# Three edge passes of a graph network on one core: some row fetches by SyncE and ScalarE, message and sums on TensorE, a sort with its fillers at the end

## The chip, the cores and the metric

The kernel runs on one core of a Trainium2 chip. The metric is the device time of one execution in microseconds (us), lower is better. Three runs of the kernel before gave 7622.03, 7620.18 and 7621.42 us, median 7621.42 us.

## The reference, cut to what matters

12500 nodes with 64 features each, 200000 edges with a source and a destination. Four layers one after the other, each on a layer-normed and rectified copy `h` of `x`, each added to `x`:

```python
h = relu(layernorm(x)); x = x + relational(h)          # mean over edges of per-relation products
h = relu(layernorm(x)); x = x + pna(h)                 # h + relu(batchnorm(linear(mean, max, min, std)))
h = relu(layernorm(x)); x = x + segment_sum(h[dst], src)
h = relu(layernorm(x))
m = relu(h[src] + edge_attr @ We.T + be)
x = x + relu((h + segment_sum(m, dst)) @ W1.T + b1) @ W2.T + b2
```

In the last three layers every edge needs one row (64 floats, 256 bytes) of the table of `h`, which is in HBM. The second and fourth layers take the row of the source for each edge in order of destination, the third the row of the destination in order of source.

## The kernel before, in words

**Edges.** The edges are padded to 128 x 1568. A partition (a lane) holds 1568 edges that follow each other in the sorted order; a column is one edge of each of the 128 lanes. Four columns are a group, and there are 392 groups in a pass.

**First part (lines 198 to 960).** VectorE sorts all edges by source. `sort_keys` (line 423 on) is a bitonic sort of 128 lanes of 2048 places, 1568 of them keys and the rest a large filler. It begins with ten stages within a lane: stage b does one `mirrored` exchange (lines 427, 428) and b exchanges at a `distance` (lines 405, 406), each exchange a minimum and a maximum over half of 2048 places. Later come `flip` (line 435, a multiplication by the sign of the lane), transposes, and swaps of partitions by DMA. The sorted table goes to HBM (line 548), and GpSimd waits for it before it fetches from it (line 582). VectorE is the only engine at work in most of that.

**Relational layer** (`relational`, from line 1034) and `norm` (line 981), which writes the table `htab[0]`.

**The three edge passes**, `pna_edges` (line 1285), `sum_edges` (line 1686), `gine_edges` (line 1823). All have this form. GpSimd issues one indirect DMA for each column (lines 1308, 1706, 1850), 1568 in a pass, each fetching 128 rows into `G`, a ring of four groups. The indices come from `win`, a small ring that VectorE fills with a copy for each group (lines 1329, 1716, 1883). A loop body (`pipeline`, line 75) is four groups. When a group's rows have landed, the other engines work on it:

- first pass: ScalarE squares and negates (lines 1317, 1319), VectorE does two running operations a column, a sum and a maximum that restart where the destination changes (lines 1341, 1345), SyncE stores the result to `r1` (line 1361).
- second pass: VectorE does one running sum a column (line 1727), SyncE stores (line 1741).
- third pass: SyncE loads edge attributes (line 1919), TensorE multiplies them by `We` into PSUM (line 1864), VectorE adds the gathered rows to PSUM's content (line 1891), ScalarE applies relu (line 1874), VectorE does the running sums (line 1903), SyncE stores (line 1929).

GpSimd takes up a new group when `win` is ready and the group four before has been consumed. After each pass `carry_over` (line 1239) joins the lanes, and a barrier between blocks follows each stage.

**Node stages.** `pna_nodes` (line 1368) fetches, with 98 indirect DMAs of GpSimd that are written out one by one (line 1437), the last edge of each node, and works in 14 chunks of 7 node columns. Per node column: two transposes and two products on TensorE (lines 1614, 1615, 1622), one copy by ScalarE (line 1654), three operations by VectorE (lines 1480, 1486, 1492). Per chunk VectorE also adds up the results and their squares for the batch norm (`add_up` line 1500, `add_up_squares` line 1507). When GpSimd has issued its fetches it adds `H` to `X` in one operation (line 1440). After the batch statistics, VectorE and GpSimd scale, add and norm seven wide blocks of 14 node columns (lines 1443, 1446, 1567 to 1602), with squares on ScalarE (line 1680). The next table goes out (line 1428). `add_sums` (line 1747) and `gine_nodes` (line 1936) are the node stages after the other passes; line 1773 is the fetch of the first of these, written out one by one too.

Two places say what a sentence can't:

```python
                            pool.wait_ge(win_ready, n + 1)                     # 1304
                            wait(pool, max_done, (n - PAR) * GRP + GRP)        # 1305
                            for k in range(GRP):
                                pool.indirect_dma_start(...)                   # 1308
...
                        pool.tensor_tensor(X[:, :, :], X[:, :, :], H[:, :, :], ALU.add)   # 1440
```

## Time and profile before

| | us |
|---|---|
| median of three runs | 7621.42 |
| the profiled execution, its own time | 7633.11 |
| its span in the profile | 7631.4 |
| GpSimd (POOL) busy | 5294.5 (69%) |
| VectorE (DVE) busy | 3246.0 (43%) |
| TensorE (PE) busy | 1252.6 (16%) |
| ScalarE (ACT) busy | 808.1 (11%) |

The profiled execution took 1.7 us more than its span, and 11.7 us more than the median of the runs. POOL's busy time counts the indirect DMA instructions that it issues. The profile's page cuts the span in 40 slices of 190.8 us; DVE is the busy engine in slices 1 to 3 (the sort), POOL in slices 6 to 40. The granted clock of TensorE is 0.50 of full speed (1.2 GHz) in most of the edge passes.

### The profile page before, as it was taken

The page shows a single profiled execution, that of the slowest core. Times are in us where ns is not written, and L with a number is a line of the kernel's source. Part 1 is how long each engine was busy: PE and PEld are TensorE (multiplying, and loading weights), DVE is VectorE, ACT ScalarE, POOL GpSimd, SP SyncE. Part 2 cuts the span into 40 slices and gives each one's busy share as a digit, 9 for nine tenths or more (in the row PEclk, how much of TensorE's full clock was granted, in tenths as well). Part 3 has the DMA queues.
Part 4 walks back from the last instruction along what each step waited for, and adds up shares of the span by engine and source line. Part 5 has one row for each costly group of instructions (what it writes and reads, how often), then busy time and mean ns, then how long its engine had stood idle before and what let it go on. Part 6 is the DMA issues. An engine that isn't in the chain of part 4 may idle for free. (4 is left out here: it accounts for less than half of the span.)

```text
span 7631.4 us, 63044 instructions
## 1 busy us (share of the span) xinstructions
PE 1252.6 (16%) x5607; PEld 1012.9 (13%) x5607; DVE 3246.0 (43%) x9592; ACT 808.1 (11%) x2433; POOL 5294.5 (69%) x5630
## 2 busy tenths in 40 slices
PE   0000830000000000410000000000033333333336
PEld 0000410000000000410000000000033333333334
DVE  9986764444444444562222222222333333333332
ACT  0000741111111111210000000000000000000001
POOL 5106657777777777647777777777677777777776
PEclk9995975555555555755555555555555555555555
DMA  1002013333333333312222222222122222222221
GB/s 47 6 17 65 0 59 128 127 128 129 127 127 127 129 128 127 97 35 52 52 52 52 52 52 52 52 52 52 46 65 65 65 65 65 65 65 65 65 65 45
DMA packets 368646, 547.60 MB, mean 72 GB/s; under 512 B 116283, under 2 KB 218555, under 8 KB 367486
## 3 DMA queue, kind: packets, MB, share of 16 engines
q1 hardware_dynamic: 200320, 361.07, 12.6%
q0 software_dynamic: 168000, 184.57, 12.3%
q10 hardware_dynamic: 288, 1.57, 0.1%
q14 instruction: 29, 0.24, 0.0%
q8 instruction: 9, 0.15, 0.0%
HBM read 217.10 MB, written 326.54 MB: 71 GB/s over the span
## 5 line engine op out<-in xcount | busy, mean ns | idle before, releaser
L1308 POOL DMA_INDIRECT G<-htab,win x1568 | 1530.6, 976 | 523.2 <-issue 343.5
L1706 POOL DMA_INDIRECT G<-htab,win x1568 | 1492.6, 952 | 508.1 <-issue 475.7
L1850 POOL DMA_INDIRECT G<-htab,win x1568 | 1495.1, 953 | 478.5 <-issue 400.8
L1864 PE MATMUL bank<-We,attr 33*128 33x64 f32 x3136 | 764.3, 422 | 1350.1 <-DMA attr<-attrT 1348.7
L1864 PEld LDWEIGHTS bank<-We,attr 33*128 33x128 f32 x3136 | 696.9, 325 | 1417.5 <-issue 752.5
L1242 PE MATMUL bank<-ident,Wo 128*128 128x128 f32 (+1 forms) x4 | 1.4, 414 | 4116.1 <-PEq L1299 2059.0
L1891 DVE TENSOR_TENSOR D<-G,bank 128x256 f32<-128x256 f32 x392 | 165.0, 421 | 1185.4 <-DMA G<-htab,win 1180.8
L1716 DVE COPY win<-row_src 128x4 int32 (+1 forms) x396 | 67.7, 172 | 1265.8 <-DMA G<-htab,win 1265.8
L1341 DVE SCALAR_TENSOR_TENSOR Wo<-Wo,gate_dst,G 128x128 f32<-128x128 f32 x1568 | 543.9, 347 | 19.3
L1242 PEld LDWEIGHTS bank<-ident,Wo 128*128 128x128 f32 (+1 forms) x4 | 0.6, 167 | 4116.9 <-issue 4116.9
L1345 DVE SCALAR_TENSOR_TENSOR Wo<-Wo,gate_max,G 128x128 f32<-128x128 f32 x1568 | 538.6, 344 | 0.1
L1727 DVE SCALAR_TENSOR_TENSOR Wo<-Wo,gate_src,G 128x64 f32<-128x64 f32 x1568 | 447.9, 286 | 193.3 <-DVE Wo L1727 23.6
L1329 DVE COPY win<-row_dst 128x4 int32 (+1 forms) x396 | 67.5, 171 | 1068.2 <-ACT G L1319 1068.2
L1903 DVE SCALAR_TENSOR_TENSOR Wo<-Wo,gate_dst,D 128x64 f32<-128x64 f32 x1568 | 447.5, 285 | 167.3 <-DVE Wo L1903 26.9
L582 POOL DMA_INDIRECT HY<-src_blocks,src_blk_i x98 | 117.1, 1195 | 386.5 <-DMA src_blocks<-HY 356.9
L1874 ACT ACTIVATE D<-D 128x256 f32<-128x256 f32 x392 | 163.3, 417 | 1816.9 <-DVE D L1891 1816.9
L1317 ACT ACTIVATE G<-G 128x256 f32<-128x256 f32 x392 | 163.1, 416 | 1742.8 <-DMA G<-htab,win 1742.8
L1255 ACT ACTIVATE lasts<-bank 64x128 f32<-64x128 f32 (+1 forms) x3 | 0.9, 308 | 2001.7 <-PE bank L1244 2001.7
L1140 ACT ACTIVATE prod<-bank,C 128x64 f32<-128x64 f32 x882 | 193.2, 320 | 51.2 <-PE bank L1120 51.0
L405 DVE TENSOR_TENSOR Z<-Z 128x1024 f32<-128x1024 f32 x156 | 191.1, 1225 | 5.3
L1120 PE MATMUL bank<-w,hT 128*128 128x384 bf16 x882 | 192.5, 328 | 0.0
L406 DVE TENSOR_TENSOR Z<-Z 128x1024 f32<-128x1024 f32 x156 | 189.9, 1218 | 0.0
(330 smaller groups left out, 2740.2 us busy)
## 6 DMA issues: line engine op xcount, KB each, us to landing
r<-Wo SPq DMA_DIRECT2D x392, 512.0 KB, 2.8
r<-Wo SPq DMA_DIRECT2D x784, 128.0 KB, 1.8
G<-htab,win POOLq DMA_INDIRECT x4704, 2.5
attr<-attrT SPq DMA_DIRECT2D x392, 64.0 KB, 1.9
X<-x SPq DMA_DIRECT2D x1, 3136.0 KB, 10.9
htab<-HY SPq DMA_DIRECT2D x2, 1568.0 KB, 5.2
htab<-HY SPq DMA_DIRECT2D x7, 448.0 KB, 2.4
htab<-HY SPq DMA_DIRECT2D x14, 224.0 KB, 2.0
```

The source lines that it names most:

```text
L405: step(dve.tensor_tensor(outs[0], ins[0], ins[1], ALU.min))
L406: step(dve.tensor_tensor(outs[1], ins[0], ins[1], ALU.max))
L1120: mm = pe.matmul(bank[3 * k + c][:, 0:384], left, right[:, cols], start=q == 0, stop=q == 3)
L1140: act.activation(prod[:, b, k, r, :], bank[3 * k + c][:, o:o + F], ACT.Copy, scale=C[:, bass.ds(m, 1), r:r + 1].rearrange("p a r -> p (a r ...
L1308: pool.indirect_dma_start(G[:, g, k, F:2 * F], None, htab[0], bass.IndirectOffsetOnAxis(win[:, g, k:k + 1], 0)).then_inc(gathered[g], 16)
L1341: dve.scalar_tensor_tensor(Wo[:, b, k, 0:2 * F], before[:, 0:2 * F], by_dst["gate"][:, t], G[:, g, k, F:3 * F], ALU.mult, ALU.add).then_in ...
L1345: dve.scalar_tensor_tensor(Wo[:, b, k, 2 * F:4 * F], before[:, 2 * F:4 * F], gate_max[:, t], G[:, g, k, 0:2 * F], ALU.add, ALU.max).then_i ...
L1706: pool.indirect_dma_start(G[:, g, k, :], None, htab[1], bass.IndirectOffsetOnAxis(win[:, g, k:k + 1], 0)).then_inc(gathered[g], 16)
L1727: dve.scalar_tensor_tensor(Wo[:, b, k, :], before, by_src["gate"][:, bass.ds(n * GRP + k, 1)], G[:, g, k, :], ALU.mult, ALU.add).then_inc( ...
L1850: pool.indirect_dma_start(G[:, g, k, :], None, htab[2], bass.IndirectOffsetOnAxis(win[:, g, k:k + 1], 0)).then_inc(gathered[g], 16)
L1864: mm = pe.matmul(bank[b][:, k * F:k * F + F], attr[:, b, k * P:k * P + P], We[:, :], start=True, stop=True)
L1903: dve.scalar_tensor_tensor(Wo[:, b, k, :], before, by_dst["gate"][:, bass.ds(n * GRP + k, 1)], D[:, b, k, :], ALU.mult, ALU.add).then_inc( ...
```

## The change

- In each pass POOL's instructions are written out one by one for all 392 groups instead of in a loop. They take the index straight from the row table `by_dst["row"]` or `by_src["row"]`; `win`, its copies and the wait for them are gone. The ring of `G` has seven groups instead of four, the store ring `Wo` four instead of two. The other engines' loop body is 28 groups (14 bodies) instead of four.
- In groups 8, 18 and 27 of each body, POOL fetches three columns and not four. The fourth column's 128 rows are fetched by single-row DMAs: lanes below `by_sp` (60, 56 and 44 in the three passes) by SyncE, the others (68, 72, 84) by ScalarE, into a tile `GR`. Each engine loads a few indices at a time into registers from `ids` and issues one DMA a row. The rows of one such column are issued during the 9 or 10 groups before the one that needs them; in the first six groups of a pass, also those of the first such column. That makes 42 columns a pass. The list `ids` is built at the start of a pass: three copies by VectorE, a transpose on TensorE, a copy by ScalarE, a store to HBM and two loads by SyncE.
- Third pass: TensorE also adds the fetched rows into PSUM with a product by the identity (and starts each bank with a product of zeros); VectorE takes relu from PSUM in one `tensor_scalar`; ScalarE's relu is gone.
- `pna_nodes`: `add_up` and `add_up_squares` become products with `ones` on TensorE, accumulated in two PSUM banks. The variance, squares and roots of the next chunk come later in the order, and the transposes of a chunk's first column after the product of the last one before. `X + H` moves to VectorE, to the end of `norm`. GpSimd's scaling of `Y` goes to VectorE; the sums of squares go to ScalarE, one node column at a time with an accumulated output; ScalarE also norms 8 of each 14 node columns.
- Sort: keys aren't multiplied by a sign first, all fillers are at the end of the lanes, and the exchanges of the first ten stages leave out blocks that hold only fillers; one `flip(0)` follows.
- Semaphores of `carry_over` and of the node stages are shared between uses.

```diff
+RING = 7
+SENT = 4
+AHEAD = 4
+PASSES = {"max": {"unroll": 28, "at": (8, 18, 27), "by_sp": 60},
+          "sum": {"unroll": 28, "at": (8, 18, 27), "by_sp": 56},
+          "attr": {"unroll": 28, "at": (8, 18, 27), "by_sp": 44}}
...
+    def share(self, i, g, lanes):
+        j = next(k for k, last in enumerate(self.at) if last >= g)
+        first = self.at[j - 1] + 1 if j else 0
+        length = self.at[j] - first + 1
+        k, quads = g - first, lanes // 4
+        todo = []
+        if isinstance(i, int) and i == 0 and j == 0 and k < length - 3:
+            todo.append((0, 0, 4 * (k * quads // (length - 3)), 4 * ((k + 1) * quads // (length - 3))))
+        if not (isinstance(i, int) and i * self.m + j + 1 == self.n):
+            todo.append((i * self.m + j + 1, (j + 1) % self.m,
+                         4 * (k * quads // length), 4 * ((k + 1) * quads // length)))
+        return todo
...
-            swaps, final = ((0, 5), (1, 6), (0, 5)), 1
+            swaps, final = ((1, 5), (0, 6), (1, 5)), 0
...
+                def filled(t, w):
+                    return t[:, 0:-(-TILES // w) * w]
...
                 for b in range(10):
                     mirrored(1 << b)
                     for d in range(b - 1, -1, -1):
-                        distance(2 << d)
+                        filled_distance(2 << d)
+                flip(0)
...
+                    for h in parts:
+                        step(dve.tensor_tensor(X[:, h, :], X[:, h, :], H[:, h, :], ALU.add))
...
+        def fetch_rows(eng, regs, table, ids, q, apart, i, g, GR, cols, landed):
+            lanes, lane_0 = (apart.by_sp, 0) if q == 0 else (apart.by_act, apart.by_sp)
+            for number, j, lo, hi in apart.share(i, g, lanes):
+                if hi > lo:
+                    eng.load(regs[0:hi - lo], ids[q:q + 1, bass.ds(number * lanes + lo, hi - lo)])
+                    for e in range(lo, hi):
+                        node = eng.snap(regs[e - lo], min_val=0, max_val=NPAD - 1)
+                        eng.dma_start(GR[lane_0 + e:lane_0 + e + 1, j, cols], table[bass.ds(node, 1), :]
+                                      ).then_inc(landed[j], 16)
...
-                        pipeline(pool, gather)
+                        for n in range(GROUPS):
+                            g, r = n % U, n % RING
+                            wait(pool, max_done, (n - RING) * GRP + GRP)
+                            for k in range(apart.columns(g)):
+                                t = n * GRP + k
                                 pool.indirect_dma_start(
-                                    G[:, g, k, F:2 * F], None, htab[0],
-                                    bass.IndirectOffsetOnAxis(win[:, g, k:k + 1], 0)).then_inc(gathered[g], 16)
+                                    G[:, r, k, own], None, htab[0],
+                                    bass.IndirectOffsetOnAxis(by_dst["row"][:, t:t + 1], 0)).then_inc(gathered[r], 16)
...
-                        pool.tensor_tensor(X[:, :, :], X[:, :, :], H[:, :, :], ALU.add).then_inc(residual, 1)
-                        pool.wait_ge(bn, BN_STEPS)
-                        for k in range(1, WIDES):
-                            pool.tensor_tensor(Y[:, wide(k), :], Y[:, wide(k), :], wide_nodes(fac2), ALU.mult
...
+                        def add_up(c):
...
+                            pe.matmul(bank[4][:, 0:CH * F], ones[:, :], Y[:, nodes(c), :].rearrange("p a f -> p (a f)"),
+                                      start=c == 0, stop=c == NCH - 1).then_inc(summed, 1)
...
+                        def spread(k):
+                            act.wait_ge(means_in, k + 1)
+                            for a in range(k * WIDE, k * WIDE + WIDE):
+                                wait(act, spreads, a - 1)
+                                act.activation(junk[:, a % 2, :], X[:, a, :], ACT.Square, bias=col["mean"][:, a:a + 1],
+                                               scale=-1.0, accum_out=col["t1"][:, a:a + 1]).then_inc(spreads, 1)
...
+                        def rows(k):
+                            act.wait_ge(turned, k + 1)
+                            for a in range(k * WIDE, k * WIDE + BY_ACT):
+                                last = act.activation(H[:, a, :], X[:, a, :], ACT.Relu, bias=col["t0"][:, a:a + 1],
+                                                      scale=col["rstd"][:, a:a + 1])
...
+                            pe.matmul(bank[b][:, 0:GRP * F], nil[:, 0:P], nil[:, :], start=True, stop=False)
...
+                            mm = pe.matmul(bank[b][:, 0:k * F], ident[:, :],
+                                           G[:, r, 0:k, :].rearrange("p k f -> p (k f)"), start=False, stop=j is None)
...
-                        def message(i, g):
-                            n, b = i * PAR + g, g % 2
-                            act.wait_ge(x_done, n + 1)
-                            act.activation(D[:, b, :, :], D[:, b, :, :], ACT.Relu).then_inc(d_done, 1)
...
+                            dve.tensor_scalar(D[:, b, :, :], bank[g % AHEAD][:, 0:GRP * F].rearrange("p (k f) -> p k f", f=F),
+                                              0.0, None, ALU.max).then_inc(x_done, 1)
```

## Rows read from the trace of the kernel before

**Rows 1.** The page: busy tenths in 40 slices of the span, POOL and DVE.

```profile
DVE  9986764444444444562222222222333333333332
...
POOL 5106657777777777647777777777677777777776
```

**Rows 2.** POOL's gathers in the three passes: ns min/median/max, start times, idle before them.

```profile
L1308 POOL DMA_INDIRECT G<-htab,win x1568: 951/955/1272, 1076.4 to 3083.3; - x196
...
L1706 POOL DMA_INDIRECT G<-htab,win x1568: 947/952/1009, 3368.7 to 5337.9; - x196
...
L1850 POOL DMA_INDIRECT G<-htab,win x1568: 947/952/1012, 5494.3 to 7466.0; - x196
```

**Rows 3.** The page's costliest groups: busy, mean ns, idle before and what ended it.

```profile
L1308 POOL DMA_INDIRECT G<-htab,win x1568 | 1530.6, 976 | 523.2 <-issue 343.5
L1706 POOL DMA_INDIRECT G<-htab,win x1568 | 1492.6, 952 | 508.1 <-issue 475.7
L1850 POOL DMA_INDIRECT G<-htab,win x1568 | 1495.1, 953 | 478.5 <-issue 400.8
```

**Rows 4.** Line 1773, POOL's fetches written out one by one: the group, and single ones in time order.

```profile
L1773 POOL DMA_INDIRECT R<-r,out_end_i x98: 947/952/1402, 5356.4 to 5482.2; - x98
...
  issue: 29.6, 97
...
5357.66 0.96 POOL L1773 DMA_INDIRECT R<-r,out_end_i  x1 [0.30 <-issue]
5358.93 0.95 POOL L1773 DMA_INDIRECT R<-r,out_end_i  x1 [0.30 <-issue]
```

**Rows 5.** DMAs issued by SyncE's queue: one-row DMAs (line 563), and a store with a register address.

```profile
L563 SPq DMA_DIRECT2D Z<-w x3: 252/253/429, 694.9 to 695.7; - x3
...
694.94 1.02 SPq L563 DMA_DIRECT2D Z<-w  x3
...
L1741 SPq DMA_DIRECT2D r<-Wo x392: 332/332/344, 3376.4 to 5341.8; - x196
L1741 SPq FUSED_REGOPS  x384: 37/37/37, 3397.2 to 5322.4; - x192
L1741 SPq MOVE r<-Wo x384: 29/29/29, 3397.2 to 5322.5; - x192
...
r<-Wo SPq DMA_DIRECT2D x784, 128.0 KB, 1.8
```

**Rows 6.** ScalarE in the first pass, from the page.

```profile
L1317 ACT ACTIVATE G<-G 128x256 f32<-128x256 f32 x392 | 163.1, 416 | 1742.8 <-DMA G<-htab,win 1742.8
```

**Rows 7.** Busy time by engine, clock, DMA share and GB/s of a stretch; queues in 5000 to 5130 us.

```profile
1076.00:3103.00 2027.00, 2.45 (x8) 1.61 (x8) 928.40 (x3534) 283.24 (x785) 1532.71 (x1570) 0.50 0.39 127
...
q0 software_dynamic: 3324, 3.41, 13.6%
q1 hardware_dynamic: 3744, 3.41, 7.5%
```

**Rows 8.** The sort in time order: an exchange; the wait of POOL for the table it makes.

```profile
199.58 1.23 DVE L405 TENSOR_TENSOR Z<-Z 128x1024 f32<-128x1024 f32 x1
200.72 1.22 DVE L406 TENSOR_TENSOR Z<-Z 128x1024 f32<-128x1024 f32 x1
201.97 1.22 DVE L405 TENSOR_TENSOR Z<-Z 128x1024 f32<-128x1024 f32 x1
...
L435 DVE TENSOR_SCALAR Z<-Z,lane_sign x9: 1285/1286/1289, 221.1 to 493.0; 128x2048 f32<-128x2048 f32 x9
...
POOL HY L582 <- DMA src_blocks<-HY: 356.9, 1, 356.9
```

**Rows 9.** The node stage after the first pass: a stretch's busy times (PE, PEld, DVE, ACT, POOL), then operations.

```profile
3103.00:3245.00 142.00, 89.23 (x454) 82.14 (x455) 81.62 (x274) 44.94 (x107) 99.97 (x99) 0.79 0.32 93
...
3243.11 13.42 POOL L1440 TENSOR_TENSOR X<-X,HY 128x6272 f32<-128x6272 f32 x1
...
3244.12 12.90 DVE L1500 TENSOR_TENSOR S<-S,HY 128x448 f32<-128x448 f32 x1
...
L1507 DVE TENSOR_TENSOR S<-S,Z x14: 612/615/624, 3145.7 to 3299.7; 128x448 f32<-128x448 f32 x14
...
L2019 PE MATMUL bank<-aT,W 64*64 64x512 f32 x28 | 27.1, 1069 | 2.8 <-ACT aT L2039 2.7
```

**Rows 10.** The end of that node stage, in time order.

```profile
3305.86 1.09 DVE L1567 TENSOR_TENSOR HY<-HY,fac 128x896 f32<-128x896 f32 x1
...
3322.71 2.91 DVE L1578 TENSOR_TENSOR HY<-X,col_mean 128x896 f32<-128x896 f32 x1
...
3345.82 1.08 DVE L1573 SCALAR_TENSOR_TENSOR X<-HY,X 128x896 f32<-128x896 f32 x1
...
3351.54 1.08 DVE L1573 SCALAR_TENSOR_TENSOR X<-HY,X 128x896 f32<-128x896 f32 x1
...
3363.72 1.09 DVE L1592 SCALAR_TENSOR_TENSOR HY<-HY,col_rstd 128x896 f32<-128x896 f32 x1
...
3367.81 0.34 DVE L1716 COPY win<-row_src 128x4 int32<-128x4 int32 x4
3368.74 0.99 POOL L1706 DMA_INDIRECT G<-htab,win  x1 [30.50 <-DVE win L1716]
```

**Rows 11.** ScalarE on nine tiles of 64 elements in a row.

```profile
902.30 1.97 ACT L1140 ACTIVATE prod<-bank,C 128x64 f32<-128x64 f32 x9 [0.86 <-PE bank L1120]
```

**Rows 12.** The end of `norm` before the first pass, in time order; median landing of its DMA.

```profile
1066.10 3.43 DVE L1011 SCALAR_TENSOR_TENSOR HY<-HY,col_rstd 128x3136 f32<-128x3136 f32 x1
...
1075.47 0.31 DVE L1329 COPY win<-row_dst 128x4 int32<-128x4 int32 x4
1076.38 0.97 POOL L1308 DMA_INDIRECT G<-htab,win  x1 [45.69 <-DVE win L1329]
...
htab<-HY SPq DMA_DIRECT2D x2, 1568.0 KB, 5.2
```

**Rows 13.** TensorE and VectorE in the third pass, from the page.

```profile
L1864 PE MATMUL bank<-We,attr 33*128 33x64 f32 x3136 | 764.3, 422 | 1350.1 <-DMA attr<-attrT 1348.7
L1891 DVE TENSOR_TENSOR D<-G,bank 128x256 f32<-128x256 f32 x392 | 165.0, 421 | 1185.4 <-DMA G<-htab,win 1180.8
L1903 DVE SCALAR_TENSOR_TENSOR Wo<-Wo,gate_dst,D 128x64 f32<-128x64 f32 x1568 | 447.5, 285 | 167.3 <-DVE Wo L1903 26.9
```

More of the change, by code:

```diff
@@ L60 @@
 BIG = 1e30
-BN_STEPS = 13
+BN_STEPS = 14
 def wait(eng, s, value):
@@ L282, in split @@
                         seen()
-                    for o in (by_dst, by_src):
-                        step(dve.memset(o["row"][:, TILES:TILES + BODY], 0))
                     dve.wait_ge(ldi, 4 * 16)
@@ L1321, in _, with square_and_negate @@
-                        pipeline(act, parts)
+                        list_ids(act, apart, side_i, turn)
+                        regs = [act.alloc_register(f"max_act{j}") for j in range(16)]
+                        def square_and_negate(a, last):
+                            square = act.activation(a[..., 2 * F:3 * F], a[..., own], ACT.Square)
+                            negate = act.activation(a[..., 0:F], a[..., own], ACT.Copy, scale=-1.0)
+                            if last:
+                                square.then_inc(parts_done, 1)
+                                negate.then_inc(parts_done, 1)
@@ new lines, in rows @@
+                        def rows(k):
[3 more added lines that the diff above has]
+                                                      scale=col["rstd"][:, a:a + 1])
+                            last.then_inc(normed_act, 1)
+                        spread(0)
+                        for k in range(1, WIDES):
+                            spread(k)
+                            rows(k - 1)
@@ L1690, in sum_edges @@
+                        rows(WIDES - 1)
+        def sum_edges():
+            apart = edge_sum
+            turn, base, copies, _ = before["sum"]
+            U = apart.unroll
+            sum_done, sent = sem("se_sum"), sems("se_sent", SENT)
+            own = slice(0, F)
             with ExitStack() as st:
@@ L1708, in _ @@
-                        pipeline(pool, gather)
+                        for n in range(GROUPS):
+                            g, r = n % U, n % RING
+                            wait(pool, sum_done, (n - RING) * GRP + GRP + 1)
+                            for k in range(apart.columns(g)):
+                                t = n * GRP + k
+                                pool.indirect_dma_start(
+                                    G[:, r, k, :], None, htab[1],
+                                    bass.IndirectOffsetOnAxis(by_src["row"][:, t:t + 1], 0)).then_inc(gathered[r], 16)
@@ new lines, in _, with rows @@
+                    @block.tensor
+                    def _(pe):
+                        turn_list(pe, apart, side_f, turn, copies)
+                    @block.scalar
+                    def _(act):
+                        list_ids(act, apart, side_i, turn)
+                        regs = [act.alloc_register(f"sum_act{j}") for j in range(32)]
+                        act.wait_ge(side_in, turn * 32 + 32)
+                        def rows(i, g):
+                            wait(act, sum_done, apart.free(i, g) * GRP + 1)
+                            act.sem_inc(act_passed, 1)
+                            fetch_rows(act, regs, htab[1], ids, 1, apart, i, g, GR, own, rows_act_2)
+                        pipeline(act, U, rows)
@@ L1875, in _, with rows @@
-                        pipeline(act, message)
+                        list_ids(act, apart, side_i, turn)
+                        regs = [act.alloc_register(f"attr_act{j}") for j in range(16)]
+                        def rows(i, g):
+                            if isinstance(i, int) and i == 0 and g == 0:
+                                act.wait_ge(side_in, turn * 32 + 32)
+                            wait(act, x_done, apart.free(i, g))
+                            act.sem_inc(act_passed, 1)
+                            fetch_rows(act, regs, htab[2], ids, 1, apart, i, g, GR, own, rows_act)
@@ L1929, in store @@
                             sp.dma_start(out_v[:, bass.ds(n * GRP, GRP), :], Wo[:, b, :, :]).then_inc(sent[b], 16)
[L1930 to L1933 removed]
+                            if isinstance(i, int) and i == 0 and g == 0:
+                                sp.wait_ge(side_in, turn * 32 + 32)
+                            fetch_rows(sp, regs, htab[2], ids, 0, apart, i, g, GR, own, rows_sp)
+                        pipeline(sp, U, load, nothing, nothing, store)
+                        for b in range(SENT):
+                            sp.wait_ge(sent[b], GROUPS // SENT * 16)
+                carry_over(r3, F, Wo[:, SENT - 1, GRP - 1, :], by_dst)
         def gine_nodes():
```

526 lines of the change are left out of this document (290 added, 236 removed).

## The prediction

> **What bounds the kernel now.** I read the busy tenths first [rows 1]: DVE is full only in the sort, and in the edge passes every engine has room but POOL, which stays at 7 tenths without ever being full. The groups of POOL's gathers say why it can't be fuller. One gather is busy for 0.95 us, and between two there is 0.30 us of "issue", in which POOL waits for nothing that the profile shows [rows 2, 3]. From first to last start I get 2006.9, 1969.2 and 1971.7 us over 1567 steps: 1.2807, 1.2567 and 1.2583 us a gather. Idle time per gather is the same in all three passes when the first start is taken out ((523.2 - 45.7)/1567 = 0.305, (508.1 - 30.5)/1567 = 0.305, 478.5/1568 = 0.305) [rows 2, 3, 10, 12]. So the waits for `win` and for the ring cost nothing; they lie inside those 0.30 us. What makes the first pass longer is its gathers (976 against 952 ns). POOL alone sets 5948 of the 7631 us, by the number of gathers.
>
> **Gathers taken from POOL.** 42 a pass: 42 x (1.2807 + 1.2567 + 1.2583) = **-159.4 us**. Writing them out must not slow them. Line 1773 is such code: 98 gathers, 0.95 us each and 0.30 between, the start-to-start time of an undisturbed one still 1.26 to 1.27 [rows 4]. The deeper ring by itself: nothing, as no ring wait is outside the 0.30. The excess of pass 1 comes with VectorE's operations, which stay; I keep it (if it went: another 24 ns x 1526 = -37).
>
> **Do SyncE and ScalarE keep up?** That is the step that decides. A loop body of 28 groups has 109 gathers: 139.6, 137.0 and 137.2 us of POOL. ScalarE has 3 x 68, 72, 84 = 204, 216, 252 rows in it, and in pass 1 two activations a group (0.416 + 0.399, x28 = 23 us) [rows 6]. The nearest row for one row's DMA is line 563, three one-row DMAs in 1.02 us: 0.34 each; a register address adds 0.037 + 0.029 [rows 5]: 0.41. Ends: 0.252 + 0.066 = 0.32, and 0.429 + 0.043 + 0.066 = 0.54 if each took what the third took. No row shows a register load. Below, it costs a register operation (0.04 us); above, a DMA's round trip, as the store that lands after 1.8 us [rows 5]; I take 0.5 us for the 7 to 9 registers, since it moves a few words and starts no DMA: 0.06 to 0.07 a row. All in, p = 0.48 (ends 0.33 and 0.8). ScalarE needs 204 x 0.48 + 23 = 121, 104 and 121 us a body: inside POOL's, with 16 us to spare. SyncE has 180 rows and 28 stores of 0.40 in pass 1: 98 us. So after the start the fetches are **covered: 0**. If p grows, ScalarE becomes the bound at 137.2/252 = 0.544 in pass 3 and (139.6 - 23)/204 = 0.572 in pass 1, and beyond both each pass pair costs 14 x (456p - 253.8) us.
>
> The Trainium skill, Runtime: NRT & Kernel Launch, section Instruction fetch mechanics, says that a register load costs about 200 ns a register even in bulk (it speaks of loads from HBM). By it p would be 0.61; no row here shows one, and the rival below prices it.
>
> **The start of a pass.** In the first six groups two columns' rows are issued: 19 on ScalarE in pass 1, 9.1 + 0.8 us a group against POOL's 5.1, so it falls behind by 29 us, and some 6 us more for the list (two DMA landings and four small steps). Behind its wait for the list stand the square and negation, and for them VectorE. The ring lets POOL run 7 groups ahead, 36 us, of which 10 are a group's own fetch, landing and sums: stall 9 us. In pass 3 the first column comes 25 us late, within the ring. **+9** (0 to +40).
>
> **Sort.** An exchange takes 2.39 us start to start for 2 x 1024 places [rows 8]; DVE's time grows by (1.09 - 0.615)/448 = 1.06 ns a place between 448 and 896 [rows 9, 10]. Stage blocks of 4, 8, 16, 32 places leave out 480 of 2048 in 10 + 9 + 8 + 7 exchanges; of 64, 448 in 6; of 128, 384 in 5; of 256, 256 in 4; 21952 places in all: -23. The added flip: +1.3 [rows 8]. VectorE alone sets this stage (POOL waits 357 us for its table [rows 8]): **-21.5**.
>
> **Node stage after pass 1.** POOL's addition of H to X takes 13.42 us and meanwhile a VectorE operation that needs 0.61 takes 12.90 [rows 9]; it delays the chunk loop after the gathers are done. Gone: **-12.3**. The same addition on VectorE at the end of `norm` is two operations of 3.43 us, beside the table's DMA of 5.2 us [rows 12]: **+1.7**. The 26 or so `add_up` operations go, 0.61 us each (bound -17), and 28 products of 448 columns come, at most 1.069 x 448/512 = 0.94 us each (bound +26) [rows 9]. Neither engine fills this loop (89 and 82 of 142 us [rows 9]) and the new order at a chunk's edge pulls the other way: **0**. Last part: from 3305.86 to 3364.81 = 59 us now, with VectorE operations of 2.9 us beside POOL's and of 1.09 without [rows 10]. An undisturbed block takes 5.72 us now [rows 10]; after the change a block has four full operations, two of 6/14 and three small: 6.0 us, x7 = 42. ScalarE has 22 operations of 0.22 us [rows 11], 4.8 + 0.3 us a block, so it stays beside; its last ones trail by 5 us: 47, **-12** (0 if an accumulating activation takes twice that).
>
> **Small.** POOL needs no copy at each pass start, 0.9 us x 3 [rows 10, 12]: **-2.7** (the third start taken as the two others). In pass 3 TensorE gets a product of zeros and one or two by the identity, 1 to 1.4 us a group beside 4 x 0.42 now, of 4.9 [rows 13]; VectorE keeps one operation like the one of 0.42. The wait for rows stands ahead of the next group's products in TensorE's order, and the ring covers it. 0.
>
> **Sum:** -159.4 - 21.5 - 12.3 + 1.7 - 12 - 2.7 + 9 = **-197**. The profiled execution was 7633.1 us: 7436. The runs' median lies 11.7 us lower, 7621.4: **7424 us**. With the bounds (-37, -17, -9; +31, +26, +12) all at once this case alone spans 7361 to 7493; most of it lies in 7380 to 7470.
>
> **Rivals.**
> - *ScalarE slightly bound*, p of 0.55 to 0.585: gives back 14 x (252 x 0.565 - 137.2) = 73 us at 0.565, up to 180. Some 7500. For it: the third of line 563 took 0.429. Against: the other two took 0.252 [rows 5]. 0.10.
> - *Slower: the register loads.* Place: ScalarE's queue in passes 1 and 3, POOL waiting for its ring behind it. It decides from p = 0.587, where 14 x (456p - 253.8) eats the 197 us. With 0.20 us a register, p = 0.61: +341, and 7765 us. For it: the bounds reach it, and no row shows a load. Against: a register operation takes 0.04. The skill's rule above is this rival. 0.10.
> - *One DMA engine as the bound.* Now a queue-1 packet takes 0.075 x 16 x 130/3744 = 0.042 us [rows 7], so a row with its semaphore takes 0.083, and 384 rows a body 32 us if one engine did them all: 23% beside the 39% of pass 1 [rows 7]. At 0.25 us a row it would be over 100% in pass 1: +100 to +180, about 7560. The skill, DMA: Bandwidth & Descriptors, section Why a DMA increments its semaphore by 16 and not by 1, says that a DMA of one partition runs on one engine, the lowest-numbered; no view of before shows engines singly. With it, 0.06, I count stalls of POOL's straight code over far longer stretches than line 1773's 98, one landing time (2 us) per 98 gathers being +93.
> - *The change doesn't do what it says*: POOL's gathers get slower by 2.7% as many small DMAs compete, and the other edits come to nothing. About 7620. 0.03.
> - Below 7380, most side gains at their bounds: 0.03.
>
> **The numbers.** Forecast 0.68. The range leaves out the slower rival, most of the last and a bit of the two between: 7380 to 7565. A measurement of this kernel tells 0.2% (15 us) from no change. Faster 0.68 + 0.10 + 0.06 + 0.03 = 0.87, same 0.03, slower 0.10.
>
> **What would show it.** Right: 1526 gathers a pass at 0.95 + 0.30, first to last start 1953, 1916 and 1919 us plus the start; ScalarE's DMA start-to-start near 0.4 us with idle stretches before the next group; DVE's operations in the node stage never above 1.1; 12.90 gone. Wrong: POOL's idle ended by VectorE or TensorE all through pass 3 and pass 1, with ScalarE's issues end to end; gathers longer than 0.98; landing of gathers well over 2.5 us.

## The result, and the profile after

Four runs of the changed kernel have a median of 7411.7 us (7411.1 to 7418.2), against 7620.8 us for the kernel before on the same chip (7619.9 to 7622.0): ratio 0.9726, 95% interval 0.9712 to 0.974, **2.7% faster**. The forecast was 7424 us, range 7380 to 7565. The profiled execution has a span of 7409.5 us, 221.9 less than the 7631.4 of before.

Page of the changed kernel, the busy tenths and the costliest groups that answer to [rows 1, 3, 13]:

```profile
DVE  9986764444444444542222222222333333333332
...
POOL 5206657777777777737777777777777777777776
...
L1439 POOL DMA_INDIRECT G<-htab,row_dst x1526 | 1480.7, 970 | 530.2 <-issue 421.7
L1870 POOL DMA_INDIRECT G<-htab,row_src x1526 | 1452.7, 952 | 554.3 <-issue 464.7
L2034 POOL DMA_INDIRECT G<-htab,row_dst x1526 | 1453.6, 953 | 465.3 <-issue 465.0
...
L1489 DVE SCALAR_TENSOR_TENSOR Wo<-Wo,gate_dst,G 128x128 f32<-128x128 f32 x1526 | 530.4, 348 | 1097.8 <-DMA r<-Wo 804.3
...
L2088 DVE TENSOR_SCALAR D<-bank 128x256 f32<-128x256 f32 x392 | 166.5, 425 | 1194.3 <-PE bank L2054 1085.6
```

The picture is the old one with fewer gathers: POOL at 7 tenths, 1526 gathers a pass, and a busy time and pause that have not moved (953 and 465.0/1525 = 0.305 us in pass 3; 0.305 before). New is the wait of VectorE in pass 1, 804.3 us for a store (`DMA r<-Wo`): the stores come late.

The same gathers by their start times (ns min/median/max, first and last start in us), against [rows 2]:

```profile
L1439 POOL DMA_INDIRECT G<-htab,row_dst x1526: 949/955/1523, 1056.8 to 3019.7; - x191
...
L1870 POOL DMA_INDIRECT G<-htab,row_src x1526: 947/952/1017, 3256.9 to 5173.9; - x191
...
L2034 POOL DMA_INDIRECT G<-htab,row_dst x1526: 947/952/1019, 5328.2 to 7246.0; - x191
```

These starts cut both spans into the same stages (us):

| stage | before | after | change | forecast |
|---|---|---|---|---|
| start to first gather | 1076.4 | 1056.8 | -19.6 | -20.7 |
| the three passes, first to last start | 5947.8 | 5797.7 | -150.1 | -150.4 |
| to the first gather of pass 2 (node stage) | 285.4 | 237.2 | -48.2 | -25.2 |
| to the first gather of pass 3 | 156.4 | 154.3 | -2.1 | -0.9 |
| after the last gather | 165.4 | 163.5 | -1.9 | 0 |

The gathers and the front of the program came as forecast. The node stage gave 23 us more than forecast, and inside it two errors of opposite sign lie on top of each other: its chunk loop (first fetch to the last of the batchnorm's small operations) went from 202.6 to 157.2 us where I had -12.3, and its last part (from there to the first gather of pass 2) from 63.1 to 62.1 where I had -12.9 with the copies. The stretches of the loop, before and after (busy us of PE, PEld, DVE, ACT, POOL, mean granted clock, DMA share, GB/s):

```profile
3103.00:3305.00 202.00, 118.60 (x592) 108.70 (x592) 124.59 (x377) 59.16 (x141) 111.50 (x99) 0.78 0.23 66
```

```profile
3037.60:3194.80 157.20, 118.73 (x646) 97.26 (x646) 96.94 (x352) 59.26 (x141) 100.73 (x98) 0.92 0.28 85
```

TensorE does 54 instructions more in the same busy time (56 for the 28 products, each float32 product being two instructions in this trace, and two fewer at the loop's end), since its mean granted clock is 0.92 and not 0.78. Both are means over pieces at 1.2 and at 2.4 GHz. In the changed kernel the second half of the loop (3115 to 3195 us) has a granted clock of 1.00, in the kernel before (3200 to 3305 us) 0.77.

The issuing of rows in pass 1, SyncE's queue in time order:

```profile
2002.06 0.38 SPq L1510 DMA_DIRECT2D r<-Wo  x1
2004.30 3.22 SPq L1412 DMA_DIRECT2D GR<-htab  x8
2008.02 0.38 SPq L1510 DMA_DIRECT2D r<-Wo  x1
2009.41 1.54 SPq L1412 DMA_DIRECT2D GR<-htab  x4
2011.45 0.38 SPq L1510 DMA_DIRECT2D r<-Wo  x1
...
SPq L1507 <- DVE Wo L1489: 16.7, 7, 5.4
```

A row takes 0.40 us, as priced. But between a store and the first row lie 1.0 to 1.9 us, and 0.5 before the next store: 5.96 us a group with 8 rows, 3.43 with 4. A body has 17 of the one and 11 of the other: 17 x 5.96 + 11 x 3.43 = 139.1 us, against 1962.9/14 = 140.2 of POOL. SyncE has next to no room in pass 1: the last line says that it waits for VectorE 16.7 us in the whole pass, 1.2 a body.

### The profile page after: what moved, and what is told of

It reads as the page before. It is cut to its first block and busy times, and to the rows that moved or that the text cites. A ratio compares the mean times of both kernels' runs of the same rounds, so it can differ in the third digit from the quotient of the medians.

```text
span 7409.5 us, 108935 instructions
## 1 busy us (share of the span) xinstructions
PE 1804.3 (24%) x6924; PEld 1276.0 (17%) x6924; DVE 3015.9 (41%) x8399; ACT 699.6 (9%) x2374; POOL 5135.0 (69%) x5491
## 3 DMA queue, kind: packets, MB, share of 16 engines
q0 software_dynamic: 163968, 180.43, 10.6%
## 5 line engine op out<-in xcount | busy, mean ns | idle before, releaser
L1439 POOL DMA_INDIRECT G<-htab,row_dst x1526 | 1480.7, 970 | 530.2 <-issue 421.7
L1870 POOL DMA_INDIRECT G<-htab,row_src x1526 | 1452.7, 952 | 554.3 <-issue 464.7
L2034 POOL DMA_INDIRECT G<-htab,row_dst x1526 | 1453.6, 953 | 465.3 <-issue 465.0
L1489 DVE SCALAR_TENSOR_TENSOR Wo<-Wo,gate_dst,G 128x128 f32<-128x128 f32 x1526 | 530.4, 348 | 1097.8 <-DMA r<-Wo 804.3
L2088 DVE TENSOR_SCALAR D<-bank 128x256 f32<-128x256 f32 x392 | 166.5, 425 | 1194.3 <-PE bank L2054 1085.6
L2054 PE MATMUL bank<-G,ident 128*128 128x256 f32 (+1 forms) x784 | 469.6, 702 | 538.3 <-DMA G<-htab,row_dst 538.1
L2054 PEld LDWEIGHTS bank<-G,ident 128*128 128x128 f32 x784 | 196.2, 311 | 609.3 <-DMA G<-htab,row_dst 605.3
L456 DVE TENSOR_TENSOR Z<-Z 128x1024 f32<-128x1024 f32 (+3 forms) x156 | 181.3, 1162 | 5.3
L457 DVE TENSOR_TENSOR Z<-Z 128x1024 f32<-128x1024 f32 (+3 forms) x156 | 180.4, 1156 | 0.0
L2048 PE MATMUL bank<-nil 128*128 128x256 bf16 x392 | 163.1, 416 | 55.5 <-DMA attr<-attrT 54.5
```

What stands on the lines that cost most here:

```text
L456: step(dve.tensor_tensor(outs[0], ins[0], ins[1], ALU.min))
L1439: pool.indirect_dma_start(G[:, r, k, own], None, htab[0], bass.IndirectOffsetOnAxis(by_dst["row"][:, t:t + 1], 0)).then_inc(gathered[r], 16)
L1489: dve.scalar_tensor_tensor(Wo[:, b, k, 0:2 * F], before_it[:, 0:2 * F], by_dst["gate"][:, t], row[:, F:3 * F], ALU.mult, ALU.add).then_inc ...
L1870: pool.indirect_dma_start(G[:, r, k, :], None, htab[1], bass.IndirectOffsetOnAxis(by_src["row"][:, t:t + 1], 0)).then_inc(gathered[r], 16)
L2034: pool.indirect_dma_start(G[:, r, k, :], None, htab[2], bass.IndirectOffsetOnAxis(by_dst["row"][:, t:t + 1], 0)).then_inc(gathered[r], 16)
L2054: mm = pe.matmul(bank[b][:, 0:k * F], ident[:, :], G[:, r, 0:k, :].rearrange("p k f -> p (k f)"), start=False, stop=j is None)
```

## The experiments

**1. Nothing fetched in rows.** POOL gathers all columns; unrolled code, ring and all other edits stay.

```diff
 def which(self, g):
-    return self.at.index(g) if g in self.at else None
+    return None
...
 def columns(self, g):
-    return GRP - (g in self.at)
+    return GRP
...
 def share(self, i, g, lanes):
+    return []
```

> The changed kernel with all 42 columns a pass given back to POOL: the lists are still made, but no row is fetched by SyncE or ScalarE; nothing of the computation is left out. Theory (the fetches are covered, so each gather off POOL is worth its start-to-start time): first to last gather start grows by 42 x 1.257 = 53 us in passes 2 and 3 and by about 44 in pass 1, +150 us, 7562. VectorE's waits for stores in pass 1 (804 us) all but vanish. Rival (the unrolled code, the deeper ring or the other edits made the gain): less than +75, under 7490.

Measured: 7565.75 us, ratio 0.9929 (0.9913 to 0.9946), 154 us over the changed kernel. POOL's gathers in that kernel:

```profile
L1440 POOL DMA_INDIRECT G<-htab,row_dst x1568: 951/955/1117, 1055.5 to 3064.8; - x196
...
L1871 POOL DMA_INDIRECT G<-htab,row_src x1568: 947/952/1013, 3303.1 to 5272.4; - x196
...
L2035 POOL DMA_INDIRECT G<-htab,row_dst x1568: 947/952/1012, 5428.9 to 7400.2; - x196
...
DVE Wo L1490 <- ACT G L1455: 1134.9, 389, 7.0
```

First to last start 2009.3, 1969.3 and 1971.3 us: the kernel before's, so unrolled code and ring by themselves give nothing. With the rows fetched, passes 2 and 3 are 52.3 and 53.5 us shorter, 1.25 and 1.27 us for each of 42 gathers: covered in full. Pass 1 is 46.4 shorter where 42 x 1.282 = 53.9 went, so the row fetches cost 7 us there. VectorE's wait for stores is gone and stands at ScalarE again (1134.9 us): the stores were late because of the rows on SyncE's queue.

**2. A ring of 4.**

```diff
-RING = 7
+RING = 4
```

> The changed kernel with RING 4 in place of 7 in the edge passes. Theory (in the steady state no ring wait is outside POOL's own 1.257 us a gather, and the ring only carries the backlog at a pass's start): POOL runs 3 groups ahead, 15 us, in place of 31; the backlog of 29 us at the start of pass 1 shows, +16 us there, and up to 10 in pass 3: +16 to +30, 7430 to 7440. Rival (SyncE is nearly saturated in pass 1, its stores come late by more than a group all the time, and the ring hides it): pass 1's gathers wait in every stretch after a group of many rows, +60 us or more.

Measured: 7459.4 us, ratio 0.9789 (0.9773 to 0.9806), +48: outside the theory's +30 and short of the rival's +60. Pass 1 is 22.7 us longer, pass 2 5.2, pass 3 13.1 (there POOL has one wait of 13.8 us for TensorE). By 1200 us POOL has started 98 gathers there and 110 in the changed kernel (whose first start is 0.4 us later), 15 us:

```profile
L1439 POOL DMA_INDIRECT G<-htab,row_dst x98: 949/955/1107, 1056.4 to 1199.6; - x98
```

```profile
L1439 POOL DMA_INDIRECT G<-htab,row_dst x110: 951/955/1122, 1056.8 to 1199.9; - x110
```

So the start of pass 1 costs what the theory said, and some 7 us more are spread over the pass: the ring also evens out SyncE's groups of 6.0 and 3.4 us. It is needed only with the rows: run 1 has the ring of seven and the start-to-start times of the kernel before.

**3. The kernel before with H added to X at norm's end**, and POOL's addition in the node stage gone.

```diff
-pool.tensor_tensor(X[:, :, :], X[:, :, :], H[:, :, :], ALU.add).then_inc(residual, 1)
...
-dve.wait_ge(residual, 1)
+for h in parts:
+    step(dve.tensor_tensor(X[:, h, :], X[:, h, :], H[:, h, :], ALU.add))
```

> The kernel before with one edit of the change alone: the addition of H to X taken off POOL's node stage and put at norm's end on VectorE. Theory as in the prediction: the 12.90 us operation is gone, -12.3, and norm is +1.7 longer: 10.6 us under the kernel before, 7610. The chunk loop (202.9 us) becomes 190. Rival (the whole shortening of that loop by 45 us comes from POOL's work being gone): loop near 157, 7577.

Measured: 7610.26 us, ratio 0.9986 (0.9977 to 0.9996), 8.9 us under the kernel before: the theory's 10.6 lies within the interval. The loop takes 179.1 us, 23.5 less in the trace. With 12.3 of that forecast, 11 are left, and the clock shows them: same instructions and order in its matmuls, another clock.

```profile
3099.00:3277.00 178.00, 107.10 (x592) 97.51 (x592) 111.86 (x376) 59.30 (x141) 97.89 (x98) 0.86 0.25 74
...
L1622 PE MATMUL bank<-W,aT 128*128 128x192 f32 x392 | 93.4, 367 | 47.6 <-ACT aT L1654 47.6
```

The same line in the profiled execution of the kernel before:

```profile
L1622 PE MATMUL bank<-W,aT 128*128 128x192 f32 x392 | 103.7, 398 | 59.7 <-ACT aT L1654 59.6
```

That execution was 11.7 us over the median of its kernel, and 11 us of slow clock in this loop are about as much. The clock in this loop in its other executions isn't recorded, so this is likely and not shown.

**4. The sort over all 2048 places.**

```diff
 def filled(t, w):
-    return t[:, 0:-(-TILES // w) * w]
+    return t[:, 0:LANE]
```

> The changed kernel with the sort going over all 2048 places, fillers included. Theory: VectorE alone sets this stage, +21952 places x 1.06 ns = +23 us, 7435. Rival (another engine or the table's stores end the stage): within 5 us of the changed kernel.

Measured: 7435.96 us, ratio 0.9761 (0.9744 to 0.9777), +24. The first gather starts at 1080.1 us in place of 1056.8, 23.3 us: the 23 us that were priced, and VectorE alone sets this stage.

**5 and 6. The node stage's two edits apart.** First the sums back on VectorE (tile S and its operations as before, TensorE's 28 products out), the new order kept:

```diff
-BN_STEPS = 14
+BN_STEPS = 13
...
+S = tmp("S", [P, 2, CH, F])
...
+def add_up(c):
+    dve.wait_ge(y_read, c * CH + CH)
+    wait(dve, summed, c)
+    dve.tensor_tensor(S[:, 0, :, :], S[:, 0, :, :], Y[:, nodes(c), :], ALU.add).then_inc(summed, 1)
...
-pe.matmul(bank[4][:, 0:CH * F], ones[:, :], Y[:, nodes(c), :].rearrange("p a f -> p (a f)"),
-          start=c == 0, stop=c == NCH - 1).then_inc(summed, 1)
```

> The changed kernel with the 28 additions of the first node stage back on VectorE in tile S (and its sums as before), the new order of means, variances, squares, roots and transposes kept. Theory A (the order, with no stall of transposes behind a chunk's roots, is what shortened the chunk loop from 179 us, the kernel before with the addition of H to X moved, to 157): loop within 5 us of 157, total within 6 us of the changed kernel. Theory B (the additions on VectorE delay its operations, 26 x 0.61 us): loop about 170 to 175, +13 to +18 us. Theory C (the products of 448 columns keep TensorE's granted clock up, 0.92 over the loop): clock about 0.86, the products of 192 columns 367 ns in place of 339, 392 x 0.028 = 11 us longer.

Then the sums on TensorE, but the old order:

```diff
-if (m + 1) % CH:
+if m + 1 < NT:
     transpose(m + 1)
 product(m)
...
-if (m + 1) % CH == 0 and m + 1 < NT:
-    transpose(m + 1)
...
-elif m % CH == 5 and c < NCH:
+elif m % CH == 4 and c < NCH:
     variance(c)
...
-if m % CH == 5 and c + 1 < NCH:
-    squares(c + 1)
-elif m % CH == 6 and c + 1 < NCH:
-    roots(c + 1)
+if m % CH == 4 and c + 1 < NCH:
+    squares(c + 1)
+    roots(c + 1)
```

> The changed kernel with the sums kept on TensorE and the old order: variance one tile earlier, squares and roots together after tile 4 of a chunk, the next chunk's first transposes ahead of the last product. Theory A (order): loop back to about 175, +18 us. Theory B (additions): within 5 us of the changed kernel. Theory C (clock by the products): clock stays at 0.92 and the loop within 6 us.

Measured: 7434.2 us (ratio 0.9741, 0.9728 to 0.9754) and 7434.97 us (0.9745, 0.9732 to 0.9759), on a chip where the kernel before took 7629.3. By the ratio each is 0.15 to 0.2% over the changed kernel, with intervals that overlap its own; the medians themselves are 22.5 and 23.3 us over its 7411.7, but from another chip. The traces, one execution of each kernel, are clearer. Loops: 176.0 and 180.6 us, against 179.1 with neither edit (run 3) and 157.2 with both. **In these traces each alone gives 3 us or nothing, the two together 22.** Run 3's traced execution was 5.3 us under its median, so the 179.1 may be as much too low: an estimate is 3 to 8 us for the order alone, up to 4 for the sums alone, 22 to 27 together. Theories A and B, which gave the gain to one of them, both fall, and so does what theory C said of run 6 (loop within 6 us of 157). The stretches, sums on VectorE first, then the old order:

```profile
3043.00:3219.00 176.00, 122.71 (x592) 104.28 (x592) 111.19 (x378) 60.04 (x141) 98.54 (x98) 0.80 0.26 75
...
L1765 PE MATMUL bank<-W,aT 128*128 128x192 f32 x392 | 100.1, 386 | 13.5 <-ACT aT L1800 13.0
```

```profile
3039.00:3219.00 180.00, 123.47 (x646) 103.38 (x646) 98.82 (x349) 59.07 (x141) 94.74 (x98) 0.89 0.25 74
...
L1741 PE MATMUL bank<-W,aT 128*128 128x192 f32 x392 | 89.2, 354 | 35.8 <-ACT aT L1793 35.7
```

With the old order the clock is 0.89, but TensorE's products wait 35.7 us for ScalarE, 13 times some 2.7 us: a copy `aT` stands behind a chunk's squares and roots. With the new order that wait is 13 us, but without the extra products the clock is 0.80 and every product takes longer.

**7. Products on TensorE for nothing.** Run 5's kernel, and 26 products as the changed kernel has them, results unused; VectorE keeps its additions.

```diff
+if m % CH == 3 and c:
+    beside(c - 1)
+elif m % CH == 5 and c:
+    beside_squares(c - 1)
```

> The kernel with the additions back on VectorE (as in the run with tile S) and besides, on TensorE, 26 products of 448 columns at the places where the changed kernel has its sums, their results not used. Theory C (the products keep TensorE's granted clock up: it was 0.92 over this loop in all six traces that have them with the new order, 0.80 with the additions on VectorE): clock 0.90 or more, products of 192 columns near 340 ns in place of 386, the chunk loop 160 to 165 us in place of 176, total 10 to 15 us under that kernel. Theory B (the additions on VectorE are what costs): the clock may rise, the loop stays at 174 to 180.

Measured: 7415.93 us, ratio 0.9731 (0.9714 to 0.9748). The loop takes 160.8 us:

```profile
3038.30:3199.10 160.80, 118.36 (x644) 98.10 (x644) 111.25 (x380) 59.26 (x141) 101.34 (x98) 0.90 0.28 83
...
L1765 PE MATMUL bank<-W,aT 128*128 128x192 f32 x392 | 85.1, 341 | 4.0 <-ACT aT L1818 4.0
```

26 products whose results nobody reads make the loop **15 us shorter** than run 5: the clock is 0.90 in place of 0.80, a product 341 ns in place of 386 (392 instructions x 45 ns = 17.6 us). Theory C holds here. VectorE's additions, still there, are worth at most the 3.6 us to the changed kernel's 157.2, since the same loop without them takes 157.2 to 159.2 us in the other traces. The times of the whole kernels say less: by the ratio this one is 0.1% under run 5, and the intervals overlap. What carries the reading is that a clock of 0.90 to 0.92 stands in this loop in all ten traces that have the products and the new order, and 0.78, 0.80 and 0.86 in the three that lack the products (the kernel before, runs 5 and 3).

**8. Five of 14 nodes on ScalarE.**

```diff
-BY_ACT = 8
+BY_ACT = 5
```

> The changed kernel with ScalarE norming 5 of a block's 14 nodes in place of 8. Theory (ScalarE sets the last part: 14 accumulating activations at 0.33 us, a root, 8 x 0.34 = 7.63 us a block, and that is why the last part gave 1 us in place of 12): a block takes 3 x 0.34 = 1.0 us less, 6.6 us, until VectorE sets it at 4 x 1.09 + 2 x 0.72 + 3 small ones = 6.4; 7 blocks: -6 to -7 us, 7405. Rival (VectorE's chain of waits sets it): no change or longer.

Measured: 7407.79 us, ratio 0.9713 (0.97 to 0.9726), an interval that overlaps the changed kernel's; the traces decide. In the changed kernel VectorE waits in each of the later blocks, and ScalarE has next to no pause:

```profile
3222.89 0.55 DVE L1708 TENSOR_TENSOR HY<-X,col_mean 128x384 f32<-128x384 f32 x1
3225.11 0.24 DVE L1711 RECIPROCAL col_rstd<-col_t 128x14 f32<-128x14 f32 x1 [1.67 <-ACT col_t L1830]
```

```profile
3224.98 2.74 ACT L1837 ACTIVATE HY<-X,col_t,col_rstd 128x64 f32<-128x64 f32 x8
3227.63 0.33 ACT L1827 ACTIVATE junk<-X,col_mean 128x64 f32<-128x64 f32 x1
3227.87 0.19 ACT L1827 ACTIVATION_READ_ACCUMULATOR junk<-X,col_mean 128x1 f32 x1
3227.96 0.34 ACT L1827 ACTIVATE junk<-X,col_mean 128x64 f32<-128x64 f32 x1
...
3232.61 2.74 ACT L1837 ACTIVATE HY<-X,col_t,col_rstd 128x64 f32<-128x64 f32 x8
```

One accumulating activation to the next is 0.33 us: 14 x 0.33 + 0.21 + 8 x 0.33 = 7.5 of the 7.63 us of a block. With five nodes VectorE goes without a pause (3225.89 - 3219.61 = 6.28 us a block), and from the batchnorm's last operation to the first gather of pass 2 it is 55.1 us in place of 62.1: -7.0.

```profile
3219.61 1.08 DVE L1696 TENSOR_TENSOR HY<-HY,fac 128x896 f32<-128x896 f32 x1
...
3224.86 0.23 DVE L1711 RECIPROCAL col_rstd<-col_t 128x14 f32<-128x14 f32 x1
...
3225.89 1.08 DVE L1696 TENSOR_TENSOR HY<-HY,fac 128x896 f32<-128x896 f32 x1
```

**9. Four columns a body in pass 2.**

```diff
-"sum": {"unroll": 28, "at": (8, 18, 27), "by_sp": 56}
+"sum": {"unroll": 28, "at": (6, 13, 20, 27), "by_sp": 56}
...
-rows_sp_2, rows_act_2 = sems("rows_sp_2", 3), sems("rows_act_2", 3)
+rows_sp_2, rows_act_2 = sems("rows_sp_2", 4), sems("rows_act_2", 4)
```

> The changed kernel with four columns of a body's 28 groups fetched in rows in pass 2 (56 of the pass's 392 last columns, SyncE 4 x 56 and ScalarE 4 x 72 rows a body) in place of three. If fetches stayed covered: 14 gathers fewer, -17.6 us, 7394. Theory (the change stands just below the bound of its row fetches; ScalarE takes 0.51 to 0.54 us a row all in): 288 x 0.525 = 151 us a body on ScalarE against POOL's 108 x 1.257 = 135.8; 14 x 15 = 215 us longer, 7610 to 7640. SyncE at 0.6 a row: 224 x 0.6 + 22 = 156, about the same.

Measured: 7591.77 us, ratio 0.9952 (0.9937 to 0.9967): 14 gathers fewer and 180 us more. Pass 2 takes 2069.4 us, 147.8 a body. ScalarE's queue is without a gap and VectorE waits for the rows:

```profile
L1870 POOL DMA_INDIRECT G<-htab,row_src x1512: 946/952/1012, 3256.9 to 5326.3; - x189
...
4199.94 100.16 ACTq L1412 DMA_DIRECT2D GR<-htab  x196
...
DVE Wo L1907 <- DMA GR<-htab: 614.9, 52, 25.4
```

196 rows in 100.16 us: **0.511 us a row, all in**, and 288 x 0.513 = 147.8. SyncE is full as well: 8 rows and a store take it 5.15 to 5.6 us, it waits for VectorE 0.5 us in the pass, and VectorE waits 820 us for stores. Which of the two queues would set the pass alone this run doesn't say.

**10 and 11. Pass 1's rows shared otherwise.** 76 of 128 on SyncE, then 44:

```diff
-PASSES = {"max": {"unroll": 28, "at": (8, 18, 27), "by_sp": 60},
+PASSES = {"max": {"unroll": 28, "at": (8, 18, 27), "by_sp": 76},
```

> Pass 1 of the changed kernel with 76 of a column's 128 rows on SyncE and 52 on ScalarE, in place of 60 and 68. Theory (SyncE is at its limit there: it waits for VectorE 16.7 us in the whole pass; a group of 8 rows and its store takes it 5.9 us, 12 rows 1.6 more): 48 rows a body more at 0.40 us = 19 us, less what room it has, 0 to 5 us: 14 x 14 to 19 = +200 to +270, 7610 to 7680. Rival (SyncE has room, since its rows are issued in 0.39 us each, 180 x 0.39 + 28 x 0.4 = 81 of 140 us): no change, 7411, or better by what ScalarE is relieved of.

```diff
-PASSES = {"max": {"unroll": 28, "at": (8, 18, 27), "by_sp": 60},
+PASSES = {"max": {"unroll": 28, "at": (8, 18, 27), "by_sp": 44},
```

> Pass 1 of the changed kernel with 44 of a column's rows on SyncE and 84 on ScalarE, in place of 60 and 68. Theory (0.51 us a row all in on ScalarE, 23 us of activations a body): 252 x 0.51 + 23 = 151.5 us a body against 140.2 now, 14 x 11 = +158, 7570. By the prediction's own price of 0.48: 144, +53, 7465. Rival (ScalarE has room in pass 1): no change.

Measured: 7827.21 us (ratio 1.0272, 1.0255 to 1.0289) and 7529.21 us (0.988, 0.9864 to 0.9896). Pass 1, and what POOL waited for beside its issue, in the two:

```profile
L1439 POOL DMA_INDIRECT G<-htab,row_dst x1526: 949/955/1127, 1057.4 to 3418.3; - x191
its engine sat idle before it (us, times) until:
  DVE Wo L1493: 498.6, 306
```

```profile
L1439 POOL DMA_INDIRECT G<-htab,row_dst x1526: 949/955/1799, 1056.4 to 3134.3; - x191
...
  DVE Wo L1493: 154.0, 114
```

With 76, the pass is 398 us longer, more than the 200 to 270 expected, because I had priced 16 more rows a column at 0.40 us. Four rows more in a group cost SyncE 2.5 us and not 1.6, since its register load grows with them: two groups of 12 rows, 25 of 8 and one of 4 are 2 x 8.33 + 25 x 5.94 + 3.46 = 168.6 us (the medians of this run's queue from store to store), and the pass takes 2360.9/14 = 168.6. Another 13 us lie between the last gather of the pass and the first fetch of the node stage (31.3 us in place of 17.9). With 44, the pass is 115 us longer, between the 158 and the 53 expected, 148.4 a body; less 23 us of activations that is 0.498 us a row on ScalarE. Both engines are thus within reach of the bound at 60 : 68, SyncE nearest.

**12. The better shares together.**

```diff
-PASSES = {"max": {"unroll": 28, "at": (8, 18, 27), "by_sp": 60},
+PASSES = {"max": {"unroll": 28, "at": (8, 18, 27), "by_sp": 56},
...
-BY_ACT = 8
+BY_ACT = 5
```

> The changed kernel with ScalarE norming 5 of 14 nodes (as in the run that had this alone, -7 us in its trace) and in pass 1 56 rows of a column on SyncE and 72 on ScalarE. Theory (POOL's waits for the ring in pass 1, 61.5 us by the waits, some 18 of them beyond its own 0.30, come from SyncE's late stores): up to 15 us less, 7390 to 7404. Rival (ScalarE with 216 x 0.51 + 23 = 133 of 140 us takes over as the late one): 7404 or a little over.

Measured: 7397.91 us, ratio 0.9707 (0.9693 to 0.972). Pass 1 is 5.7 us shorter (1056.1 to 3013.3), SyncE waits for VectorE 110.3 us in place of 16.7, the last part of the node stage keeps its 7, the span is 7397.8 us, 11.7 under the changed kernel. By its median this beats both kernels, though against the changed kernel the intervals of the ratios still overlap.

## Why the prediction was right, and where its steps were not

- **What bounds it.** Right. Run 1: every gather off POOL in passes 2 and 3 gives its start-to-start time, and nothing else in those passes does.
- **ScalarE's share.** Right, with p = 0.48 against 0.498 to 0.513 measured and 0.544 as the point from which it bounds. The two rivals on it (p from 0.55, p = 0.61) fall. The register loads, the unknown that I set at 0.5 us each, have a median of 0.72 us on ScalarE. For 4 registers the shortest is 0.48; in pass 3, where no group has under 8, the shortest is 0.71: an estimate from the two is 0.06 us a register and 0.24 for the load itself. The Trainium skill, Runtime: NRT & Kernel Launch, section Instruction fetch mechanics, gives about 0.2 us a register. It speaks of loads from HBM, these are from SBUF, and the trace doesn't bear it out for them. The rows of the changed kernel, ScalarE in passes 1 and 3, then SyncE in all three, and six of its loads in 27 us of pass 1:

```profile
L1409 ACTq TENSOR_LOAD <-ids x381: 481/723/1625, 1102.0 to 2977.7; - x191
...
L1409 ACTq TENSOR_LOAD <-ids x377: 712/725/1224, 5404.0 to 7199.1; - x189
```

```profile
L1409 SPq TENSOR_LOAD <-ids x380: 465/1192/1701, 1102.7 to 2996.1; - x190
...
L1409 SPq TENSOR_LOAD <-ids x381: 460/783/1216, 3299.5 to 5134.0; - x191
...
L1409 SPq TENSOR_LOAD <-ids x373: 462/650/985, 5401.7 to 7199.0; - x187
...
L1409 SPq TENSOR_LOAD <-ids x6: 657/1100/1539, 2002.6 to 2027.6; - x6
```

- **SyncE's share. The step that failed unseen.** I had "180 rows and 28 stores of 0.40 in pass 1: 98 us", room for 40. It is 139.1. A row is 0.40, but the load of a group is not the 0.5 us that I had for it: in pass 1 a load of 8 registers takes 1.49 us in the median, one of 4 registers 0.69, and another 0.5 us pass before the next store. The forecast came true with no room left: run 10 puts the price of 48 rows more a body at 398 us. The rivals named only ScalarE; the nearest danger was on the other queue.
- **One DMA engine as the bound.** Falls. I priced a row with its semaphore at 0.083 us of a DMA engine. In the trace's DMA records of the changed kernel ScalarE's queue has one packet of 256 bytes for each of its 9408 rows, 15 ns in the median, and one of 4 bytes beside it, 9 ns: 384 rows a body are 9.2 us, and not even one engine that took them all would be near its limit. Which engine takes them no view shows.
- **Start of pass 1, +9.** 7 us by run 1, for all of the pass's row fetches. Right in size, and partly by luck. By the start times POOL is 4 us behind run 1 at its 55th gather, 1 us ahead at the 872nd and 8 behind at the last. In run 12, where SyncE has four rows a column fewer and ScalarE four more, it is 7 behind at the 55th and only 2 at the last. So the stall at the start is real, but the pass makes up for it; what remains at the end comes from SyncE's full queue, which the prediction had at 98 of 140 us.
- **Sort, -21.5**, and norm +1.7: right (run 4; -19.6 for the stage with the copies).
- **H added to X, -12.3.** Right by run 3: 8.9 us, where 12.3 less norm's 1.7 is 10.6.
- **Sums and order in the node stage, 0.** Failed: -22 us. I had called it nothing since "neither engine fills this loop". The loop is set by a chain through three engines, with a wait at each chunk's edge, and by TensorE's clock. I priced the 28 products as time that TensorE spends (bound +26) and not by what the work does to the granted clock, which fell outside my bounds on the other side. Without the order they give nothing in the trace of run 6, without the products the order gives 3 in that of run 5.
- **Last part of the node stage, -12.** Failed: -1. The 0.22 us of an activation [rows 11] is one of nine in a row that read PSUM. Here both kinds read SBUF: an accumulating one takes 0.33 with its read, and one with scale and bias a node, which has no accumulator, 0.34. So the accumulator alone doesn't explain the difference; whether the place read from does wasn't tried. I had "0 if an accumulating activation takes twice that"; half as much more on all 22 was enough: 7.5 us a block where I had 5.1. ScalarE sets the part, and run 8 gets back 7.
- **The sum.** -197 against -209 by the medians and -221.9 by the profiled executions. The error is +11 for the last part, -22 for the loop, and about -11 more in the profiled executions, which would be the clock of the kernel before (not shown, see run 3) and which the medians don't share. Two errors of opposite sign made the total look better than its parts: that the median came within 12 us is in part luck.

## What to carry to other kernels

When small DMAs are handed to idle queues, price each queue from its own whole cycle (wait, store, register load, rows), not from the rows alone: here 0.40 us a row became 0.51 on ScalarE and, with a store in each group, 0.66 (run 9, 147.8/224) to 0.77 (pass 1, 139.1/180) on SyncE, and the second queue, thought to have 40 of 140 us free, was the one without room. For a loop in which a chain goes from engine to engine, an edit that removes a wait and one that changes the clock must be tried together as well as apart: each gave 3 us or nothing in the traces, both gave 22. And where a helper takes over part of a block, balance it by the operation's measured start-to-start time in that form.

## What was not expected of the hardware

- TensorE's mean granted clock in the loop of the node stage was 0.78, 0.80 and 0.86 in the three traces with 592 matmul instructions, 0.89 with 54 more and the old order's waits, and 0.90 to 0.92 with 52 or 54 more and few waits. Work for nothing made the loop 15 us faster.
- The same code and order showed 0.78 and 0.86 in two executions (the kernel before, and run 3 with POOL's addition out), 31 ns a product of 192 columns.
- A register load from SBUF took 0.72 us in the median on ScalarE, and on SyncE 1.19, 0.78 and 0.65 in the three passes. SyncE's medians mix loads of 4 and of 8 registers in changing shares. Apart (by the rows that follow each load), 4 registers took 0.69, 0.64 and 0.65 us, 8 registers 1.49, 0.90 and 0.88; ScalarE's took 0.49 and 0.72. So only the load of 8 is much longer in pass 1, where the stores are of 512 KB and not of 128. That the store is what delays it is a reading of these rows and wasn't tried apart.
- An activation with an accumulator is two instructions, 0.33 us and a read of 0.19 us that starts 0.24 us later, 0.33 us from one to the next. One without, from SBUF with scale and bias a node, took 0.34.
